# Two graph layers as dense bf16 products with a count matrix, in place of gathers and one-hot sums

### What is the reference?

```python
# third layer
h = x @ W.T                       # W: L2_gnn_W
norm = dinv[src] * dinv[dst]      # with self loops; dinv = deg ** -0.5
out = segment_sum(h[src] * norm[:, None], dst) + b
# fourth layer
agg = segment_sum(x[src], dst)
h = relu((agg + x) @ W1 + b1)
out = h @ W2 + b2
# around each layer
x = _layernorm(x + layer(x))
```

### What does the change do?

The third and fourth layers' passes of gathers are dropped. In their place stands a matrix of counts (how many edges go from node s to node d), 49 x 49 blocks of 128 x 128 in bf16, kept in HBM, with the identity added on the diagonal. A table row is split into three bf16 parts, so that a block's product has 3 x 128 columns; 4802 such products make both layers.

The count blocks are built during the second layer's pass, two blocks of source times two of destination ("a pair") at a time, 625 pairs. The sort key of the second list now orders the edges by source block, and a bucket holds the edges of one source block and one window of two destination blocks. VectorE makes two scaled one-hot matrices of a bucket's sources, ScalarE makes the sign of each edge's place against the first place of each row, TensorE multiplies them, and ScalarE copies the result to SBUF, from where it is stored. Bucket sizes come from a histogram made at the start by 800 matmuls, which also replaces the counting passes (29 on ScalarE and 20 on VectorE for dst, 49 on ScalarE for src). One flag, read at run time, selects the old form for lists that are not sorted or buckets over 128 edges.

The diff, cut to its core:

```diff
+PAIRS = NW * NW          # NW = 25 windows of two blocks, WN = 256
+FIRST_PAIRS = 8
+UNIT_SB = 25
+UNITS = 2 * NW
+UNIT_BUFS = 4
...
+def pairs_by(tick):
+    return min(max((tick - FIRST_PAIRS) * PAIRS // (TICKS - FIRST_PAIRS), 0), PAIRS)
...
# vector
-            for b in range(ACT_BELOW + 1, NB + 1):
...
-                q = own(e.tensor_scalar(count_junk, list_index["dst"][:, :], float(b * P), 0.0, ALU.is_ge, ALU.add,
-                                        accum_out=below[0][:, b:b + 1]))
+            for q in range(HQ):
...
+                for b in range(NB):
+                    e.tensor_scalar(hist_s[q % 2][:, b, :], block_of["src"][:, q * HC:(q + 1) * HC], float(b), None,
+                                    ALU.is_equal)
+                for b in range(ACT_HIST, NB + 1):
+                    ins = e.tensor_scalar(hist_t[q % 2][:, b, :], block_of["dst"][:, q * HC:(q + 1) * HC], b - 0.5, 0.5,
+                                          ALU.is_ge, ALU.subtract)
...
+                def pair_turn(j):
+                    if j < PAIRS:
+                        if j >= PAIR_RING:
+                            e.wait_ge(pair_done, j - PAIR_RING + 1)
+                        for k in range(4):
+                            q = 2 * j + k // 2
+                            ins = e.tensor_scalar(pair_src[:, j % PAIR_RING, k, :], iota_b, edge_src[:, q:q + 1],
+                                                  (0.5, -0.5)[k % 2], ALU.is_equal, ALU.mult)
+                        ins.then_inc(pair_hot, 1)
...
# scalar
-            def count_below(i, index, last):
...
+                for b in range(ACT_HIST):
+                    ins = e.activation(hist_t[q % 2][:, b, :], block_of["dst"][:, q * HC:(q + 1) * HC], ACT.Sign,
+                                       bias=off_bias[0:EP, b:b + 1])
...
+                def pair_turn(j):
+                    if j < PAIRS:
...
+                        for k in range(2):
+                            q = 2 * j + k
+                            ins = e.activation(pair_sign[:, j % PAIR_RING, k, :], row_start[w % ROWS_DEEP][:, :], ACT.Sign,
+                                               scale=-1.0, bias=edge_at[:, q:q + 1])
+                        ins.then_inc(pair_signed, 1)
+                    n = j - 2
+                    if n >= 0:
+                        e.wait_ge(pair_done, n + 1)
...
+                        e.copy(staged[n // CHUNK % 2][:, 2 * (n % CHUNK):2 * (n % CHUNK) + 2, :],
+                               pair_bank[n % 2][:, :].rearrange("p (k d) -> p k d", k=2)).then_inc(pair_kept, 1)
...
# tensor
+                def dense_layers():
+                    e.wait_ge(pair_kept, PAIRS)
+                    for w in range(2 * NW):
+                        layer, n = w // NW, w % NW
+                        if w > 1:
+                            e.wait_ge(dense_taken, w - 1)
+                        for h in range(2):
+                            u = 2 * w + h
+                            e.wait_ge(unit_in[u % UNIT_BUFS], unit_value(u))
+                            for at in range(UNIT_SB * h, min(UNIT_SB * (h + 1), NB)):
+                                if layer == 1 and n == 0 and at % 2 == 0:
+                                    e.wait_ge(parts_made, at // 2 + 1)
...
+                                for k in range(len(unit_blocks(n))):
+                                    ins = e.matmul(bank[2 * (w % 2) + k][:, 0:3 * D],
+                                                   units[u % UNIT_BUFS][:, at - UNIT_SB * h, k * P:(k + 1) * P],
+                                                   node_parts[layer][:, at, :], start=(at == 0), stop=(at == NB - 1))
+                            ins.then_inc(units_done, 1)
...
+                def pair_turn(j):
...
+                    for k in range(2):
+                        to = pair_bank[j % 2][:, k * WN:(k + 1) * WN]
+                        e.matmul(to, pair_src[:, j % PAIR_RING, 2 * k, :], pair_sign[:, j % PAIR_RING, k, 0:WN],
+                                 start=True, stop=False)
+                        ins = e.matmul(to, pair_src[:, j % PAIR_RING, 2 * k + 1, :],
+                                       pair_sign[:, j % PAIR_RING, k, 1:WN + 1], start=False, stop=(pair != w))
...
+            def hist_turn(q):
...
+                for f in range(HC):
+                    ins = e.matmul(bank[3][0:NB + 1, 0:NB], hist_t[q % 2][:, :, f], hist_s[q % 2][:, :, f],
+                                   start=(q == 0 and f == 0), stop=(q == HQ - 1 and f == HC - 1))
...
# sync
+                        e.dma_start(adjacency[w, :, at:at + CHUNK * 2 * WN],
+                                    staged[c % 2][:, :, :].rearrange("p s d -> p (s d)")).then_inc(pairs_out[c % 2], 16)
...
+                        e.dma_start(units[u % UNIT_BUFS][:, 0:n, :].rearrange("p s d -> p (s d)"),
+                                    adjacency[w, :, lo * WN:(lo + n) * WN]).then_inc(unit_in[u % UNIT_BUFS], 16)
```

More of the change, by code:

```diff
@@ L28 @@
 NO_NODE = 7000
+EP = 125
+EF = E // EP
+HQ = 4
+HC = EF // HQ
+ACT_HIST = 24
+NW = -(-NB // 2)
+WN = 2 * P
+SBS = 2 * NW
+BUCKETS = NW * SBS
+BG = 10
+BP = BUCKETS // BG
+PLACE_BITS = 17
+FAR_ROW = float(PLACES - 1)
+PAIRS = NW * NW
+FIRST_PAIRS = 8
+CHUNK = 5
+A_CHUNKS = PAIRS // CHUNK
+ROWS_DEEP = 2
+PAIR_RING = 3
+UNIT_SB = 25
+UNITS = 2 * NW
+UNIT_BUFS = 4
+assert EP * EF == E and HQ * HC == EF and BP * BG == BUCKETS and BP <= P
 SRC_BITS, EID_BITS = 13, 17
@@ L140, in background_turns, with pairs_at, unit_blocks @@
     return (1, 1 + (t % 5 == 0))
+def pairs_by(tick):
+    return min(max((tick - FIRST_PAIRS) * PAIRS // (TICKS - FIRST_PAIRS), 0), PAIRS)
+def pairs_at(tick):
+    last = TICKS - 1
+    return range(pairs_by(tick), pairs_by(tick + 1) + (2 if tick == last else 0)) if tick <= last else range(0)
+def unit_blocks(n):
+    return [b for b in (2 * n, 2 * n + 1) if b < NB]
 def build_program(nc, A, out):
@@ L252, in build_program @@
         rank_end = part([P, 2, NB])
+        hist_at = taken[0]
+        flip = part([P, SF], U32)
         chunk_rank, chunk_end = rank_end[:, 0, :], rank_end[:, 1, :]
@@ new lines, in build_program @@
+        taken[0] = message_at
+        staged = [part([P, CHUNK * 2, WN], BF16) for _ in range(2)]
+        row_start = [part([P, WN + 1]) for _ in range(ROWS_DEEP)]
+        starts_t = part([NB, P])
+        degrees = part([P, NB])
+        taken[0] = before_ring - NB * 3 * D // 2
+        assert taken[0] >= message_at + CHUNK * 2 * WN + ROWS_DEEP * (WN + 1) + P + NB
+        node_parts = [part([P, NB, 3 * D], BF16)]
+        assert taken[0] == before_ring
+        pair_src = local[0][:, 0:PAIR_RING * 4 * P // 2].bitcast(BF16).rearrange("p (n k m) -> p n k m", n=PAIR_RING, k=4)
@@ new lines, in build_program @@
+        pair_sign = pick[0][:, 0:PAIR_RING * (WN + 1)].bitcast(BF16).rearrange("p (n k m) -> p n k m", n=PAIR_RING, k=2)
+        part_left = [t[:, :] for t in (mats["L1_gnn_Wn"], mats["L1_gnn_We1"], mats["L1_gnn_We2"], rows["L0_gnn_bias"])]
+        below_diag = mats["L0_gnn_W"]
+        iota_b = rows["L0_gnn_att_src"][:, 0:P // 2].bitcast(BF16)
+        ident_b = rows["L0_gnn_att_src"][:, P // 2:P].bitcast(BF16)
+        taken[0] = 0
+        node_parts.append(part([P, NB, 3 * D], BF16))
+        dense_sum = [part([P, 2, D]) for _ in range(2)]
@@ new lines, in build_program @@
+        dense_res = [part([P, 2, D]) for _ in range(2)]
+        dense_rest = part([P, 2, D])
+        dense_turned = [part([P, 2 * D]) for _ in range(2)]
+        dense_relu = [part([P, 2 * D]) for _ in range(2)]
+        assert taken[0] <= before_ring - NB * 3 * D // 2
+        unit_words = UNIT_SB * WN // 2
+        units = [arena[:, before_ring + k * unit_words:before_ring + (k + 1) * unit_words].bitcast(BF16)
+                 .rearrange("p (s d) -> p s d", s=UNIT_SB) for k in range(2)]
+        assert 2 * unit_words <= RING * (D + 2) and 2 * unit_words <= (NB + 1) * (D + 2)
@@ L485, in step_table @@
                 after(t)
-                t = own(e.scalar_tensor_tensor(size_row, chunks[:, :], 64.0, tie[:, :], ALU.mult, ALU.add))
+                t = own(e.scalar_tensor_tensor(size_row, chunks[:, :], 0.0 if dense and i == 0 else 64.0, tie[:, :], ALU.mult, ALU.add))
                 after(t)
@@ L503, in step_table @@
                                 ).then_inc(ranks_made, 1)
+                if i == 0:
+                    t = own(e.tensor_tensor_reduce(out=size_junk, in0=chunks[:, :], in1=ident[:, 0:NB], scale=1.0,
+                                                   scalar=0.0, op0=ALU.mult, op1=ALU.add, accum_out=first_row[:, :]))
+                    after(t)
+                    t = own(e.tensor_tensor(first_row[:, :], end_col[:, :], first_row[:, :], ALU.subtract))
+                    after(t)
+                    own(e.tensor_scalar(first_row[:, :], first_row[:, :], float(P), None, ALU.mult))
                 for _ in range(3):
@@ L563, in step_table @@
                                                 ALU.bitwise_and))
```

(147 more changed lines are left out.)

2577 lines of the change are left out of this document (1466 added, 1111 removed).

### Where does the old version spend its time?

How to read it: one execution, slowest core, us unless ns; L and a number is a source line. 1 busy time by engine, 2 the same in 40 slices (tenths; PEclk the granted TensorE clock), 3 DMA queues, 4 the chain that set the end, 5 groups by cost and what they waited for, 6 DMA issues and landing times.

```text
span 4981.0 us, 60078 instructions
## 1 busy us (share of the span) xinstructions
PE 2874.8 (58%) x15993; PEld 2194.9 (44%) x15993; DVE 2732.7 (55%) x8720; ACT 1093.8 (22%) x2627; POOL 3422.9 (69%) x3625
## 2 busy tenths in 40 slices
PE   2677777778566644444444466666666444444444
PEld 2565666666465534343333333333333333333333
DVE  6899888888789943334343333333333333333333
ACT  3786666667400001000000100000000000000000
POOL 1777766767333377777777577777777677777776
PEclk8999999989699955555555599999999655555555
DMA  5766655667199922222222122222222122222221
GB/s 117 184 160 155 145 141 144 147 150 168 38 298 327 329 72 53 56 55 56 54 56 54 43 55 55 57 55 57 56 55 57 50 54 57 54 56 55 55 57 49
DMA packets 459000, 490.22 MB, mean 98 GB/s; under 512 B 87499, under 2 KB 361119, under 8 KB 458662
## 3 DMA queue, kind: packets, MB, share of 16 engines
q0 software_dynamic: 127744, 288.26, 22.1%
q1 hardware_dynamic: 266472, 167.00, 12.6%
q10 hardware_dynamic: 64446, 31.07, 2.2%
HBM read 359.41 MB, written 126.58 MB: 98 GB/s over the span
## 4 chain that ended last, share of the span: by engine, by line
DVE 33%; PE 27%; issue 22%; DVEq 6%; DMA 5%; ACT 3%; POOL 2%; ACTq 1%; SPq 0%; POOLq 0%
PE bank L1783 21%; DVE acc L994 14%; DVE arena L1037 5%; DMA message_table<-arena 4%; DVEq L769 3%; DVE acc L880 3%; DVEq L766 2%; POOL arena L1806 2%; DVE arena L461 2%; DVE arena L776 1%; PE bank L1633 1%; DVE arena L460 1%; DVE arena L1122 1%; PE bank L1768 1%; PE bank L1615 1%
## 5 line engine op out<-in xcount | busy, mean ns | idle before, releaser
L1806 POOL DMA_INDIRECT arena<-node_table,pick x1664 | 1585.8, 953 | 552.0 <-issue 506.7
L1783 PE MATMUL bank<-arena 128*128 128x128 f32 x4992 | 1051.2, 377 | 1510.4 <-DVE arena L1037 882.8
L994 DVE TENSOR_TENSOR acc<-acc,bank 128x128 f32 x2496 | 720.6, 289 | 1954.6 <-PE bank L1783 1661.7
L1783 PEld LDWEIGHTS bank<-arena 128*128 128x128 f32 x4992 | 913.4, 274 | 1737.5 <-DVE arena L1037 1025.9
L1806 POOL DMA_INDIRECT arena<-gat_table,pick x832 | 863.1, 1037 | 346.2 <-issue 245.1
L1806 POOL DMA_INDIRECT arena<-message_table,pick x832 | 811.7, 976 | 256.1 <-issue 252.6
L1768 PE MATMUL bank<-arena,ones_b 128*128 128x512 bf16 x2080 | 495.4, 385 | 0.0
L1037 DVE TENSOR_TENSOR arena<-iota_free,local 128x512 f32<-128x512 f32 x624 | 428.7, 687 | 0.5
L1696 PE MATMUL bank<-arena 128*128 x1664 | 255.8, 309 | 122.5 <-DVE arena L1122 80.6
L880 DVE SCALAR_TENSOR_TENSOR acc<-acc,arena,bank 128x129 f32 x832 | 287.0, 345 | 51.2 <-issue 22.7
L1376 ACT ACTIVATE rstd<-moments,eps_col 128x4 f32<-128x4 f32 (+2 forms) x39 | 11.6, 297 | 1358.0 <-DVE moments L1013 1358.0
(11 more groups left out here) (268 smaller groups left out, 3537.3 us busy)
## 6 DMA issues: line engine op xcount, KB each, us to landing
message_table<-arena POOLq DMA_DIRECT2D x208, 256.0 KB, 5.4
filter_table<-arena SPq DMA_DIRECT2D x196, 256.0 KB, 3.4
xt<-edge_cols SPq DMA_DIRECT2D x131, 256.0 KB
arena<-filter_table SPq DMA_DIRECT2D x416, 64.0 KB
arena<-filter_table ACTq DMA_DIRECT2D x416, 64.0 KB
arena<-node_table,pick POOLq DMA_INDIRECT x1664
arena<-edge_cols SPq DMA_DIRECT2D x65, 256.0 KB
arena<-gat_table,pick POOLq DMA_INDIRECT x832
```

The source lines that it names most:

```text
L994: e.tensor_tensor(a, a, banks[t % len(banks)][:, s * P:(s + 1) * P], ALU.add).then_inc(sums, 1)
L1783: ins = e.matmul(banks[n % depth][:, s * P:(s + 1) * P], hots[n % depth][:, s, :], gathered[:, slot(n, s), 0:D], start=True, stop=True)
L1806: e.indirect_dma_start(out=dst, out_offset=None, in_=table, in_offset=bass.IndirectOffsetOnAxis(ap=index, axis=0)).then_inc(done, 16)
```

### How fast was the old version?

| what | value |
|---|---|
| median of 3 runs | 4977.58 us (4965.56 to 4982.45) |
| profiled execution | span 4981.0 us; of the timed runs, 4982.45 us is the nearest |
| TensorE, matmuls | 2874.8 us busy, 58% |
| VectorE | 2732.7 us busy, 55% |
| ScalarE | 1093.8 us busy, 22% |
| GpSimd | 3422.9 us busy, 69% |
| HBM | 359.41 MB read, 126.58 MB written |

### What was predicted before the run?

The prediction took GpSimd's gathers to bound the kernel where the change acts, with ScalarE just reaching them in the paired pass. It summed 2,854 + 35 + 10 + 90 + 778 + 50 = 3,817, said 3,825 us, 8 in 10 between 3,730 and 3,990.

### Faster or slower?

New time over old: 0.8832, so faster.

The changed kernel took 4393.34 us (median, 4387.05 to 4398.51) against 4974.06 us of the kernel before on the same chips: a ratio of 0.8832, interval 0.8816 to 0.8849. That is 581 us faster, where about 1,150 us were forecast. Two runs in a slow state are left out of all medians here, one of a later repeat (3891.66 us, where its other five took 3754 to 3764) and one of the kernel before (12680.43 us).

What follows compares the result with a forecast made beforehand.

Steps and rivals of the forecast that it cites:

- the term for the pass: Second layer's pass: ScalarE's 1,007 us just reaches the old 1,064 us; waits between engines add about 90 us.
- ScalarE alone as the limit: Second layer's pass: ScalarE's Sign passes and copies, 1.47 us per pair, 1,007 us in all; VectorE and TensorE have less.
- The dense part: End of kernel: 4,802 products at 0.162 us, 778 us, plus 50 us for first loads, layer turn and tail.
- The part ahead: Before the second layer's pass: histogram replacing ScalarE passes adds 35 us, bucket gathers and key work 10 us.
- The strongest way to the other side: Dense part at lower clock (1,556 us), paired pass about 1.5 times its length: near 5,050 us; slower given 0.015.

Runs made afterwards that it cites:

- a later repeat: The kernel with TensorE's pairs one tick later, run again beside the kernel with both orders: 3757.78 us.
- the products moved ahead: Changed kernel with TensorE doing the pairs of tick n behind the product of tick n + 1: 3760.92 us; with ScalarE's copy also done twice, 4028.0 us.

### Why was the prediction wrong?

- **The main cause.** The changed kernel is faster by 581 us rather than 1,150 because the pairs, woven into the second layer's pass, made TensorE and VectorE take turns. The pass, from its first gather to the first dense product, went from 1,098 to 1,755 us. VectorE made a tick's one-hots only behind block sums that wait for TensorE's product of the same tick, and TensorE did the next product only behind the pairs that need those one-hots. With TensorE's pairs moved one tick later, and not one instruction changed otherwise, the pass took 1,123 us and the kernel 3760.92 us: 632 us less. With VectorE's one-hots moved ahead of the sums instead it took 3906.3 us.
- **The step that failed** is the term for the pass. It took ScalarE as the busiest engine (1,007 us of work against 1,064 us of gathers), called TensorE and VectorE lighter, and gave 90 us for all waits between engines. The work was sized well: ScalarE was busy for 915 us of the pass, and a pair cost it 0.455 x 2 + 0.576 = 1.49 us against 1.47 forecast. What the waits added was 657 us, not 90. Busy sums say how long a pass takes only if the engines' streams can overlap, and the order of the calls in the whole diff ruled that out. With TensorE's pairs one tick later they did overlap: the pass was only 26 us longer than the old one, well under the 90 us allowed. The Trainium skill, page "TensorE: Matmul & The Clock Gate", section "Architectural detail: the array is 16× 32×32, not 1× 128×128", says that ScalarE and VectorE take instructions strictly in order, and it has TensorE pull only weight loads ahead. The trace agrees: TensorE idled 3.07 us before a tick's first pair and took the next product only behind the pairs, although that product's one-hots are made two turns earlier and GpSimd, its buffers full, was waiting for it.
- **The clock, a second term that was missing.** In the turn-taking TensorE idled about 3 us in a tick, the granted clock fell from 1.00 to 0.50 just before the pairs began, and a 256-column matmul took 0.21 us instead of 0.11. Filling that idle time with 20 unneeded matmuls per tick raised the clock in the pass from 0.70 to 0.92 and saved 144 us (4249.35 us). At most the low clock cost some 300 us, an estimate from the spacing of matmuls inside a tick (2,500 pair matmuls at 0.21 instead of 0.11 us, 1,664 of the products at 0.16 instead of 0.13). So of the 632 us between 330 and 488 are the turn-taking itself. The same page of the Trainium skill, section "HAM oscillation — how this bites in real kernels", describes a loop that idles in each round and so begins each round throttled; the trace agrees in kind, with the clock at 1.00 when the idle stretch begins and at 0.50 when the pairs do.
- **ScalarE alone as the limit** was the forecast's picture and is refuted for the changed kernel. Doing each copy twice added about 390 us of ScalarE work (625 x 0.62) and 214 us of time; with the products moved ahead, 267 us. There ScalarE is close behind GpSimd, 86% busy in the pass.
- **The dense part was right, in part by luck.** 4,802 products of 384 columns at 0.162 us plus 50 us made 828 us; from the first product to the end it took 824 us, at a granted clock of 0.99. Two small errors cancelled: a product took 0.168 us (805.5 us busy / 4,802), 28 us more in sum, and loads, turn and tail took 19 us instead of 50. The reads of some 80 MB per layer kept up: TensorE was busy for 816 of 833 us.
- **The part ahead was nearly right.** 45 us were forecast and 58 measured, nearly all of it at the start: the first layer's gathers begin at 158.0 us instead of 104.9. The 800 histogram matmuls take 76 us of TensorE and end only at 101.5 us.
- **The strongest way to the other side**, dense products at the lower clock and a stretched pass, came true in its second half only: the pass was 1.60 times its old length, the dense part kept the full clock.

### What carries over to other kernels?

When work is woven into a loop that is bound by one engine, write down for one turn of the loop which release each engine's instructions wait for, in program order, before adding up busy times. If engine A's added work stands between its wait for B and what B waits for next, the two take turns however idle they look; here moving the added work one turn later on one engine cut 4393.34 us to 3760.92 us. Don't take a second such shift for more of the same: with the one-hots moved ahead as well it took 3879.73 us.

### What did the runs show that I had not expected?

- TensorE's granted clock switches within single ticks of 7 us, between 1.00 and 0.50. Work without use in the idle stretch paid for itself: 4,000 more matmuls, 144 us less.
- A gather on GpSimd took 997 ns on average beside a busy VectorE (80%) and 944 ns at the median; single ones took 1.30 us. Why was not settled: with fp32 in place of bf16 as the one-hots' input it was 981 ns, and in the kernel before, with VectorE busy 39% of the pass, it was 976 ns.
- 800 bf16 matmuls of 49 columns took 76 us, 0.095 us each; by their columns alone, going by the 384-column products (0.168 us), they would take 0.021 us.
